# Two-layer graph network: layer two's closing stage programmed inside its edge loop

## The diff under test

The closing stage is no longer a stage of its own behind a barrier; every engine's part of it stands behind, or in, its drain of the edge loop. GpSimd gathers a block's rows when the count of stored merge pieces has reached a number computed ahead, in layer one, for that block. The pieces are shifted by 16 items: the first takes 16 items, all later ones 32, and each is handled 4 steps earlier. ScalarE recomputes h one block per step in the drain, VectorE adds the bias to h and beta to x in five parts. The projection adds h in PSUM by a product with the identity. Statistics, normalisation and store go by chunks of 5 blocks. The buffers of the closing stage lie in the memory of the queries. The last 64 items' rows of the table are zeroed at the end of layer one's edge loop, and a node whose computed sub-group number is out of range reads row zero.

```diff
-DRAIN = 28
+DRAIN = 25
...
-PARTS = -(-L1.items // PART)
+AHEAD = L1.items % PART
+PARTS = L1.items // PART + 1
+assert 0 < AHEAD < PART and AHEAD % TURN == 0
...
+            net.got = q1[:, 0:got_size].bitcast(F32).rearrange("p (b c) -> p b c", c=ROW)
+            net.h, net.closed = (q1[:, at:at + h_size].bitcast(F32).rearrange("p (b d) -> p b d", d=D)
+                                 for at in (got_size, got_size + h_size))
             run(edges1, q1)
-        with nc.sbuf_tensor("h_again", [P, NB, D], F32) as h:
-            net.h = h
-            run(nodes2)
...
-        chain(dve.tensor_scalar(row, row, float(L1.items * SLOTS - 1), 0.0, ALU.min, ALU.max))
+        chain(dve.tensor_scalar(self.cap[:, :], sub[:, 0:1], float(SUBS), float(L1.items * SLOTS - 1), ALU.is_lt,
+                                ALU.mult))
+        chain(dve.tensor_scalar(row, row, self.cap[:, 0:1], 0.0, ALU.min, ALU.max))
         chain(dve.tensor_copy(net.final[:, :], row))
+        chain(dve.tensor_scalar(group, row, float(SLOTS * (PART - AHEAD)), None, ALU.add))
+        self.quotient(dve, group, group, SLOTS * PART)
+        chain(dve.tensor_scalar(group, group, 16.0, 16.0, ALU.mult, ALU.add))
+        dve.tensor_copy(self.piece_i[:, :], group).then_inc(self.pieces_ready, 1)
...
+            last = net.table[(L1.items - 2 * PART) * SLOTS:, :].rearrange("(p n) c -> p n c", p=P // 2)
+            nothing = net.zeros[0:P // 2, 0:2 * ROW].bitcast(F32)
+            sp.dma_start(last, spread(nothing.unsqueeze(1), [P // 2, SLOTS, ROW])).then_inc(it.stored, 16)
...
+class Close:
...
+    SUMS = (6 * BANK, 0, 2 * BANK)
...
+    def project(self, pe, carried, parts):
+        net = self.net
+        def turn(b):
+            pe.wait_ge(self.got[b // CHUNK], 16 * CHUNK)
+            if b >= 2:
+                pe.wait_ge(self.copied, b - 1)
+            pe.transpose(self.turned_at(b), net.got[:, b, 0:D], net.ident[:, :]).then_inc(self.turned, 1)
+        def add(b):
+            c = b // CHUNK
+            if b % CHUNK == 0:
+                if c == len(self.SUMS) - 1:
+                    pe.wait_ge(carried, parts)
+                if c >= len(self.SUMS):
+                    pe.wait_ge(self.normed, (c - len(self.SUMS) + 1) * CHUNK)
+            pe.matmul(self.sums(b), net.ident[:, :], net.h[:, b, :], start=True, stop=False)
+            pe.wait_ge(self.copied, b + 1)
+            pe.matmul(self.sums(b), self.at[:, b % 2, :], self.wt[:, :], start=False, stop=True)\
+                .then_inc(self.product, 1)
+        pe.wait_ge(self.w_copied, 1)
+        turn(0)
+        for b in range(NB):
+            if b + 1 < NB:
+                turn(b + 1)
+            add(b)
+    def scale_rows(self, act):
+        net = self.net
+        def copies(c):
+            for b in self.blocks(c):
+                act.wait_ge(self.turned, b + 1)
+                if b >= 2:
+                    act.wait_ge(self.product, b - 1)
+                act.copy(self.at[:, b % 2, :], self.turned_at(b)).then_inc(self.copied, 1)
+        def deviation(c):
+            act.wait_ge(self.aggr, (c + 1) * AGGR)
+            act.activation(net.rstd[:, self.part(c)], net.mv[:, self.part(c), 1], ACT.Sqrt, bias=net.eps[:, 0:1],
+                           scale=1.0).then_inc(self.std_ready, 1)
+        def normal(c):
+            act.wait_ge(self.scale_ready, 2 * (c + 1))
+            for b in self.blocks(c):
+                act.activation(net.closed[:, b, :], self.sums(b), ACT.Identity, bias=net.shift[:, b:b + 1],
+                               scale=net.rstd[:, b:b + 1]).then_inc(self.normed, 1)
+        copies(0)
+        for c in range(self.PARTS):
+            if c + 1 < self.PARTS:
+                copies(c + 1)
+            deviation(c)
+            if c:
+                normal(c - 1)
+        normal(self.PARTS - 1)
...
+    def measure_rows(self, dve):
...
+        def measure(c):
+            st, mv, tmp = (t[:, self.part(c), :] for t in (net.st, net.mv, net.tmp_rows))
+            mean, var, half, both = mv[:, :, 0], mv[:, :, 1], tmp[:, :, 0], tmp[:, :, 1]
+            dve.wait_ge(self.product, (c + 1) * CHUNK)
+            for b in self.blocks(c):
+                dve.bn_stats(net.st[:, b, :], self.sums(b)).then_inc(self.stats, 1)
...
+        def finish(c):
+            t = net.closed[:, self.part(c), :]
+            dve.wait_ge(self.normed, (c + 1) * CHUNK)
+            dve.tensor_tensor(t, t, spread(net.vec2[:, 1, :].unsqueeze(1), [P, CHUNK, D]), ALU.mult)\
+                .then_inc(self.v_done, 1)
+            dve.wait_ge(self.v_done, c + 1)
+            dve.tensor_tensor(t, t, net.x[:, self.part(c), :], ALU.add).then_inc(self.finished, 1)
+        for c in range(self.PARTS + 1):
+            if c < self.PARTS:
+                measure(c)
+                scale(c)
+            if c:
+                finish(c - 1)
...
+            pool.wait_ge(queries, L1.steps)
+            for b in range(NB):
+                ready = pool.value_load(net.pieces[0:1, b:b + 1], min_val=16, max_val=16 * PARTS)
+                pool.wait_ge(kept, ready)
+                settle(pool, passed_pool)
+                pool.indirect_dma_start(net.got[:, b, :], None, net.table,
+                                        bass.IndirectOffsetOnAxis(ap=net.final[:, b:b + 1], axis=0))\
+                    .then_inc(close.got[b // CHUNK], 16)
...
+            def piece(c):
+                if isinstance(c, int) and c == 0:
+                    return 0, AHEAD, PART - AHEAD
+                return c * PART - (PART - AHEAD), PART, 0
...
-                batches = min(2 * c + 2, BATCHES) if isinstance(c, int) else c * 2 + 2
+                batches = c * 2 + 1
...
-                if s == 1 and there(unit - 2) and within(unit - 2, PARTS):
-                    load_borders(unit - 2)
-                if s == 3 and there(unit - 3) and within(unit - 3, PARTS):
-                    store_lefts(unit - 3)
+                if s == 5 and there(unit - 1) and within(unit - 1, PARTS):
+                    load_borders(unit - 1)
...
-                if s == 2 and there(c - 1) and within(c - 1, PARTS):
-                    carry(c - 1)
-                if there(c) and within(c, PARTS):
-                    if s == 2:
-                        pack(c)
-                    if s == 3:
-                        take_sizes(c)
-                    if s == 4:
-                        fall(c)
+                if s == 6 and there(c) and within(c, PARTS):
+                    carry(c)
+                if s >= 6 and there(c + 1) and within(c + 1, PARTS):
+                    if s == 6:
+                        pack(c + 1)
+                    if s == 7:
+                        take_sizes(c + 1)
+                if s == 0 and there(c) and within(c, PARTS):
+                    fall(c)
                 if within(n, L1.steps):
                     next_index(n, s, unit)
+                if isinstance(n, int) and n == L1.steps + W_TURN + 1:
+                    close.take_weights(act)
+                if isinstance(n, int) and 0 <= n - L1.steps < NB:
+                    i = n - L1.steps
+                    if i == 0:
+                        act.wait_ge(queries, L1.steps)
+                    act.activation(net.h[:, i, :], net.x[:, i, :], ACT.Relu, bias=net.shift[:, i:i + 1],
+                                   scale=net.rstd[:, i:i + 1]).then_inc(again, 1)
 
             over_units(act, L1.steps, step, PEELED)
+            close.scale_rows(act)
...
+                if s == 7 and there(c + 1) and within(c + 1, PARTS):
+                    peaks(c + 1)
                 if there(c) and within(c, PARTS):
+                    if s == 0:
+                        shares(c)
                     if s == 3:
-                        peaks(c)
-                    if s == 4:
-                        shares(c)
-                    if s == 7:
                         scaled_rows(c)
+                if isinstance(n, int) and n >= L1.steps and (n - L1.steps) % CHUNK == CHUNK - 1:
+                    biases((n - L1.steps) // CHUNK)
+            def biases(c):
+                part = slice(c * CHUNK, (c + 1) * CHUNK)
+                if c == 0:
+                    dve.wait_ge(w_loaded, 64)
+                dve.wait_ge(again, (c + 1) * CHUNK)
+                dve.tensor_tensor(net.x[:, part, :], net.x[:, part, :],
+                                  spread(net.vec2[:, 2, :].unsqueeze(1), [P, CHUNK, D]), ALU.add)
+                dve.tensor_tensor(net.h[:, part, :], net.h[:, part, :],
+                                  spread(net.vec2[:, 0, :].unsqueeze(1), [P, CHUNK, D]), ALU.add).then_inc(biased, 1)
             over_units(dve, L1.steps, step, PEELED)
+            close.measure_rows(dve)
...
-                if s == 3 and there(c) and within(c, PARTS):
-                    turn_chain(c)
-                if s == 5 and there(c) and within(c, PARTS):
+                if s == 7 and there(c + 1) and within(c + 1, PARTS):
```

(186 more changed lines are left out.)

5 lines of the change are left out of this document (3 added, 2 removed).

## The program it belongs to

```python
h = jnp.maximum(_layernorm(x), 0.0)
...
    exp_l = jnp.where(mask[:, None], jnp.exp(masked_logits - max_v[dst]), 0.0)
    attn = exp_l / (sum_exp[dst] + 1e-12)          # per relation and destination
    out = out + segment_sum(attn[:, :, None] * v, dst)
...
out = out @ out_proj_w.T + out_proj_b
g = out + h
g = (g - mean(g)) / sqrt(var(g) + 1e-5) * ln_gamma + ln_beta
return x + g
```

## The kernel as it stood

| | us |
|---|---|
| median of 3 runs (lowest, highest) | 2682.61 (2677.88, 2685.36) |
| profiled execution: its own time | 2679.41 |
| profiled execution: span | 2677.8 |
| last gather of the edge loop issued | 2554.9 |
| first gather of the closing stage issued | 2608.0 |
| last operation of VectorE ends | 2668.7 |

### Its profile

The page is one execution under the profiler, slowest core; times in us unless marked ns, Lnnn a source line. Parts: engine busy times, 40 slices in busy tenths (PEclk is TensorE's granted clock), DMA queues, the critical chain, the costliest instruction groups (busy, mean ns, idle before and its releaser), DMA issues. The chain is left out here.

```text
span 2677.8 us, 50554 instructions
## 1 busy us (share of the span) xinstructions
PE 2071.2 (77%) x11734; PEld 1691.9 (63%) x11735; DVE 1862.4 (70%) x4150; ACT 507.2 (19%) x1655; POOL 1756.7 (66%) x1796
## 2 busy tenths in 40 slices
PE   2499988999999999976575777777777777777752
PEld 1288888889888999875344555555555555555532
DVE  3577776555555655655776888888788887888744
ACT  2200000000000000005651222222222222222123
POOL 1577777777777777740017777777777777777713
PEclk9655555555555555557786777777777777678665
DMA  3544444444444444451499666666666666656621
GB/s 86 158 118 119 118 122 119 124 125 127 127 125 127 128 129 126 127 103 14 154 328 289 181 157 159 161 155 160 158 158 160 159 157 158 160 155 159 156 42 52
DMA packets 276405, 377.66 MB, mean 141 GB/s; under 512 B 70962, under 2 KB 213903, under 8 KB 276353
## 3 DMA queue, kind: packets, MB, share of 16 engines
q0 software_dynamic: 84816, 235.59, 33.4%
q1 hardware_dynamic: 187952, 139.66, 19.0%
q10 hardware_dynamic: 3588, 1.84, 0.3%
HBM read 320.87 MB, written 56.04 MB: 141 GB/s over the span
## 5 line engine op out<-in xcount | busy, mean ns | idle before, releaser
L1684 POOL DMA_INDIRECT kv_<-kv,idx_ x912 | 881.2, 966 | 478.2 <-issue 266.7
L1165 POOL DMA_INDIRECT kv<-kv,idx x808 | 821.8, 1017 | 270.2 <-issue 222.5
L1273 PE MATMUL psum<-msg,oh 128*128 128x128 f32 x1616 | 620.3, 487 | 48.2 <-issue 31.2
L2019 PE MATMUL psum<-q,oht_ 128*128 x2736 | 351.1, 254 | 224.1 <-DVE prod_ L1864 199.1
L1273 PEld LDWEIGHTS psum<-msg,oh 128*128 128x128 f32 x1616 | 432.3, 327 | 72.2 <-issue 72.0
L2019 PEld LDWEIGHTS psum<-q,oht_ 128*128 128x128 bf16 x2736 | 257.6, 104 | 344.0 <-issue 288.3
L1275 PEld LDWEIGHTS psum<-msg,oh 128*128 128x128 f32 x1616 | 437.6, 330 | 0.0
L1220 DVE TENSOR_TENSOR prod<-kv,psum 128x512 f32<-128x512 f32 x202 | 138.8, 687 | 336.4 <-DMA kv<-kv,idx 335.2
L2050 PE MATMUL psum<-msg_,oh_ 128*48 128x144 f32 x1824 | 361.1, 366 | 12.9 <-issue 8.6
L1275 PE MATMUL psum<-msg,oh 128*128 128x8 f32 x1616 | 348.7, 290 | 0.0
L1263 PE MATMUL psum<-q,oht 128*128 x2424 | 313.0, 297 | 42.7 <-DVE prod L1220 41.2
(11 more groups left out here) (305 smaller groups left out, 2085.5 us busy)
## 6 DMA issues: line engine op xcount, KB each, us to landing
rows_<-key_rows SPq DMA_DIRECT2D x228, 128.0 KB, 3.9
rows<-local_rows SPq DMA_DIRECT2D x202, 128.0 KB, 3.2
table<-out_ SPq DMA_DIRECT2D x228, 78.8 KB
kv<-qkv SPq DMA_DIRECT2D x25, 660.0 KB
kv_<-kv,idx_ POOLq DMA_INDIRECT x912
kv<-kv,idx POOLq DMA_INDIRECT x808
q_parts<-q_parts SPq DMA_DIRECT2D x25, 480.0 KB
q<-q_parts SPq DMA_DIRECT2D x25, 480.0 KB, 8.0
```

The source lines that it names most:

```text
L1165: pool.indirect_dma_start(kv[:, s, i, :], None, net.kv0, bass.IndirectOffsetOnAxis(ap=idx[:, s, i:i + 1], axis=0))\
L1273: pe.matmul(net.psum[:, cols(blocks[i] * D, D)], oh[:, s, i, :], msg[:, s, i, 0:D], start=False, stop=False, skip_group_check=True)
L1684: pool.indirect_dma_start(kv[:, s, i, :], None, net.kv1, bass.IndirectOffsetOnAxis(ap=idx[:, s, i:i + 1], axis=0))\
L2019: last = pe.matmul(ps[:, i * D:(i + 1) * D], oht[:, o, i * P:(i + 1) * P], q1[:, cols(groups[i] * (3 * D) + part * D, D)], start=(part == ...
```

## Timing with the edit

The kernel now needs 0.78% less time.

The changed kernel took 2663.05 us (2656.64 to 2667.39, 6 runs) against 2683.99 us of the kernel before in the same comparison: ratio 0.9922, 95% interval 0.9907 to 0.9937, or 21 us less. The profiled execution took 2659.09 us, its span is 2657.5 us.

What follows compares the result with a forecast made beforehand. The serial tail behind the edge loop, newly limited by TensorE's projection: start 2601, 38 us to 2639, about 10.5 us vector work, 9 us store, span 2658.5 against 2677.8. Predicted 2662 us, between 2650 and 2674.

Steps and rivals of the forecast that it cites:

- its own sum: Whole kernel: span 2658.5 us against 2677.8, 19 us less; the stated prediction was 2662 us.
- The 34 us of final gathers and the barrier leave the path: Tail behind layer two's edge loop: most final gathers run beside the drain, so about 34 us and the barrier go.
- only two or so blocks wait for the last piece: Final gathers: two or so blocks wait for the last merge piece, but TensorE reaches them late.
- TensorE starts behind the biases: Start of projection: TensorE begins only behind the drain, the recomputed h and the biases, near 2601 us.
- The last piece loads earlier: Drain: pieces shifted half a unit, so the last no longer queues behind its neighbour; load near 2581 us, before 2587.3.
- 16.5 us later its left rows leave PSUM: Drain's last piece: the same 16.5 us from load, so left rows leave PSUM near 2597.5 us, before 2603.8.
- The projection begins at 2601: Closing stage: TensorE's projection starts near 2601 us, behind the drain, recomputed h and biases.
- The projection takes 38 us: Closing stage on TensorE: 1.75 us per block, 44 us for 25 at low clock; 38 taken, last product at 2639.
- 6 to 7 us per chunk of VectorE and ScalarE binding instead: Closing stage: if TensorE's clock rises in the dense stretch, VectorE's and ScalarE's 6 to 7 us per chunk bind.
- Behind the last product 10.5 us of vector work and 9 us of store: End of kernel: statistics, normalisation, gamma and residual about 10.5 us, against 21 before, then 9 us of store.
- The loop keeps its phases and its limit: Layer two's edge loop: relative phases and limit unchanged, gathers issued until 2555 us; the change acts only behind it.
- The strongest way to be slower: Chunk handshakes 14 us each instead of 8, zeroing lengthens layer one's end: about 2692 us; chance of slower 0.04.

## Afterwards

### Why the prediction was right, and where its steps were off

The forecast was 21 us less, at 2662 us (its own sum, a span 19 us shorter, gives 2663.3 against the 2682.61 us it started from); 2663.05 us was measured, 21 us less. That the figure was hit so closely is luck: two errors of 15 and 17 us cancelled. The direction and the main mechanism, gathers and barrier leaving the path, were right. The main cause is that two serial stretches behind the last edge work were taken apart, for about as much each. Doing projection, statistics, normalisation and store in chunks of 5 blocks, alone and behind the old barrier, gave 10.9 us (2673.99 us). Holding the early gathers back until the last merge piece was stored cost 12 us (2675.30 against 2663.05 us). Each of the two figures is known to about 5 us. The shift of the pieces is worth some 5 us (2668.22 us without it). Against that, the last gather of the edge loop came 9.7 us later in the trace (2563.71 against 2553.97).

Step by step:

- *The 34 us of final gathers and the barrier leave the path, only two or so blocks wait for the last piece, and TensorE starts behind the biases.* Right. Two gathers waited for the last piece, as forecast, and TensorE started its projection behind the biases (idle 5.89 us, released by VectorE).
- *The last piece loads earlier, since it no longer queues behind its neighbour; 16.5 us later its left rows leave PSUM.* The size was near, the reason wrong. The load came 28.8 us behind the last gather (27 forecast, 33.3 before), but it still came right behind its neighbour's multiplication u on VectorE, which ended at 2592.37, 0.1 us before the load at 2592.47. What moved is the neighbour, by half a unit: with the pieces back in their old steps the load came 34.0 us behind the last gather. The piece itself took 17.7 us, since a pair of bias operations of 0.81 us each now stands in VectorE's order between its coefficients and u.
- *The projection begins at 2601.* Off: 2615.98. Of the 15 us, 9.7 came from ahead of the last gather, which the forecast held fixed at 2554; 2.9 from the drain; 2.4 from the seven recomputed blocks of h and two pairs of bias operations that follow the last piece on ScalarE and VectorE (5.85 us measured, 3.5 assumed).
- *The projection takes 38 us (44 at the low clock, 1.75 us per block).* This is the term that was most mis-sized: it took 21.3 us, 2615.98 to 2637.31. At the low clock a block came every 1.06 us, at the high one every 0.55:

```profile
2617.37 0.42 PE L1660 MATMUL psum<-ident,q 128*128 128x128 f32 x1
...
2618.43 0.42 PE L1660 MATMUL psum<-ident,q 128*128 128x128 f32 x1
...
2621.02 0.27 PE L1660 MATMUL psum<-ident,q 128*128 128x128 f32 x1
...
2621.57 0.27 PE L1660 MATMUL psum<-ident,q 128*128 128x128 f32 x1
...
2636.92 0.39 PE L1671 MATMUL psum<-wt_out,at 128*128 128x128 f32 x2
```

  The price came from busy times in the kernel before (0.42 us for a turn, 0.66 for a product, which is two instructions); back to back at the low clock, the turn takes 0.21 us of the chain and each product 0.43. At the high clock TensorE was no longer the limit: it stood idle three times, for 0.78, 1.36 and 2.66 us, released each time by ScalarE. And the granted clock was 0.54 in the window from 2610 to 2620 us, in which the dense work began, and 1.00 in the next. The forecast had named the rise, with 6 to 7 us per chunk of VectorE and ScalarE binding instead (5.7 measured), but took 38 us, between that and 44. The Trainium skill, "TensorE: Matmul & The Clock Gate", in "What's actually happening", says that the throttled state is the default and that activity releases it; the trace agrees, with 0.50 in 2600 to 2610 us and 1.00 in 2620 to 2630.
- *Behind the last product 10.5 us of vector work and 9 us of store.* Measured 12.0 (2637.31 to 2649.29) and 8.2. The 5.7 us cadence of VectorE and ScalarE per chunk bound, so the last chunk's statistics began only at 2641.85.
- *The loop keeps its phases and its limit; the change acts only behind it.* This step failed. The piece numbers lengthened a stage of layer one by 3.4 to 3.8 us: 14.1 us from the store of local_rows to the next stage's first load in the four kernels with them, 10.3 to 10.7 in the three without. And the loop's gathers took 1162.5 to 1166.3 us from first to last in the four kernels with the closing stage inside, 1158.8 to 1160.5 in the three with the old loop; the cause of that is open.
- *The strongest way to be slower: 14 us of handshakes per chunk, and a longer end of layer one by the zeroing of the table.* Neither showed: a chunk took 5.7 us, and from layer one's last gather to layer two's first lie 215.7 us in the changed kernel, 215.4 in the one without zeroing and piece numbers and with its final gathers held back.

So the start of the projection was 15 us late and the projection 16.7 us short, and the end of the span, 2657.5 against 2658.5 forecast, was hit by two errors that cancelled.

### What to carry to other kernels

Where a serial tail stands behind a long loop, look for what in it needs only part of the loop's result, and for what can be done in chunks; here each gave 11 to 12 us. The chunks did not need the early gathers; early gathers without the chunks were not run. Before pricing a dense stretch by rows of instructions that stood alone, take their spacing back to back and the clock that dense work is granted. And ask what the early start must know: seven small operations and one tiny move at the end of an early stage gave back some 3.5 us, about a sixth of the net gain, though they computed only 25 numbers.

### What the runs showed of the hardware that was not expected

A gather that GpSimd starts while VectorE multiplies a piece's rows (u<-vr,psum) is often held up. Such a gather in the changed kernel's timeline, with the operations of VectorE behind u:

```profile
2154.52 0.79 DVE L2189 TENSOR_TENSOR u<-vr,psum 65x640 f32<-65x640 f32 x1
2154.63 2.03 POOL L1865 DMA_INDIRECT kv_<-kv,idx_  x1 [0.30 <-issue]
...
2155.23 0.34 DVE L2072 TENSOR_SCALAR oht_<-rows_,part 128x512 bf16<-128x512 f16 x1
2155.49 0.35 DVE L2129 TENSOR_TENSOR oh_<-lane,rho 128x192 f32<-128x192 f32 x1
```

Counted over the loop, 21 gathers of the changed kernel start inside such a u and take 1.64 us in the mean; the other 891 take 0.96. In the kernel before it is 22 gathers with 1.35 us, the others 0.96. Not all of them are held: 19 of the 21 take over 1.3 us, and 15 of the 22. A held gather ends about 2.14 us after u started, wherever in u it began (0.11 us in: 2.03; 0.56 in: 1.58). All gathers of the loop over 1.6 us in all seven traces are of this kind: 3 in the kernel before, 4 and 4 in it with only the chunked closing stage or only the piece numbers added; and with the closing stage inside the loop 11 in the changed kernel, 6 with its pieces on the old borders, 12 with its final gathers held back, and 12 with those held back and the piece numbers left out. The excess is 14.3 us in the changed kernel (21 times 1.64 less 0.96) and 8.7 before, which is 5.6 of the 7.5 us by which the loop is longer. It is 8.1 to 8.8 us in the three traces with the old loop and 12.3 to 14.3 in the four with the closing stage inside. Why the loops meet these moments differently, no run tells.

The end of the hold can be told. In the rows above, oh_<-lane,rho, which reads two tiles in SBUF, ends at 2155.84 and the gather at 2156.66, 0.82 us behind it. In the kernel with its pieces on the old borders, one gather of the closing stage starts in a u that oh_ follows directly, without the comparison oht_ between them:

```profile
2585.83 0.79 DVE L2187 TENSOR_TENSOR u<-vr,psum 65x640 f32<-65x640 f32 x1
...
2586.26 1.45 POOL L1877 DMA_INDIRECT q<-table,final  x1 [0.30 <-issue]
...
2586.54 0.35 DVE L2127 TENSOR_TENSOR oh_<-lane,rho 128x192 f32<-128x192 f32 x1
```

Again it is 0.82 us from the end of oh_ (2586.89) to that of the gather (2587.71). And in the changed kernel one gather of the closing stage lasts through two pairs of bias operations, which also read two tiles in SBUF, and ends 0.82 us behind the last of them:

```profile
2590.05 4.62 POOL L1877 DMA_INDIRECT q<-table,final  x1 [0.30 <-issue]
...
2593.04 0.81 DVE L2232 TENSOR_TENSOR q<-q,vec 128x640 f32<-128x640 f32 x1
```

From the start of layer two's loop on, the seven traces have 136 gathers over 1.3 us, and each ends 0.81 to 0.83 us behind the end of a VectorE operation with both inputs in SBUF.

The Trainium skill, "SBUF — State Buffer", in "Who interferes with whom", has VectorE and GpSimd share a pair of ports, and lets a VectorE operation with at most one SBUF input outside the two-port modes not contend. u reads one operand from SBUF and one from PSUM, so by that rule the hold should come from a neighbour. The trace agrees as to its end, which comes with oh_. The comparison oht_ between them is not needed, as the gather of 1.45 us shows. But oh_ lasts only 0.35 us, and gathers that start inside it took at most 1.16 us. So a long hold begins earlier, while u runs; which operation begins it the runs do not tell.
